# Five weight sums of each phase's first group on GpSimd, running sums between slab sums, another load order, and attention from the second token half

### Which function is being tuned?

```python
x = x + 0.5 * ffn(layernorm(x))
x = x + attn(layernorm(x))
x = x + 0.5 * ffn(layernorm(x))

def ffn(x):                       # weights 8192 x 4096 and 4096 x 4096
    x12 = einsum('bsk,mk->bsm', x, w12) + b12
    x1, x2 = split(x12, 2, axis=-1)
    return einsum('bsm,nm->bsn', silu(x1) * x2, w3) + b3

def attn(h):                      # H = 32, KV = 8, D = 128, within one token
    q, k, v = h @ Wq, h @ Wk, h @ Wv
    q, k = rope(q), rope(k)       # the same position for all heads of a token
    k, v = repeat(k, 4), repeat(v, 4)
    scores = einsum('bshd,bstd->bsht', q, k) / sqrt(D)
    return einsum('bsht,bstd->bshd', softmax(scores), v) @ Wo
```

### What does the change do?

GpSimd, which until now only issued transfers, makes the five weight sums of each phase's first group (g_sum), between its transfers, counted by a semaphore of its own (cg); VectorE makes those of all other groups. VectorE interleaves the first group's running sums (v_add) with the slab sums (v_slabs_ln, v_transition), and makes the two halves of slab 6 apart. The first group's fifth product is no longer copied by ScalarE. The matmuls that spread the reciprocal deviation over the partitions run after position 0 of the second group instead of after position 6 of the first. At the start the weight blocks are requested between the input's pieces, the squares' matmuls follow the sums' in pairs, and position 2 of group 0 runs between input pieces. Attention takes the tiles of the second token half first; two of the slab subtractions after it go to GpSimd inside the loop, position 0 of the output projection's first group runs in quarters within the last blocks, position 2 right after, and the last three blocks share the output copies two and two between ScalarE and VectorE instead of three and one.

The diff, cut to its core:

```diff
+FIRST = {1: 1, 2: 2, 4: 3, 6: 4, 3: 5, 5: 6}
 def VP(G, n):
-    return VBASE[G] + n
+    return VBASE[G] + (FIRST.get(n, n) if index(G) == 0 else n)
+def done(G, pos):
+    if G in (0, 72) and pos in (1, 2):
+        return 7 * G + 4 - pos
+    return 7 * G + pos + 1
+def nsum(G, n):
+    if index(G) == 0:
+        return 5 * PHASE[G] + n
+    return 5 * (G - PHASE[G] - 1) + n
+def order_sum(G, pos):
+    return {2: 1, 4: 2, 3: 3}.get(pos, pos - 1) if G == 0 else pos - 1
 def mtile(G):
@@ -339,6 +363,28 @@
         PL = {AP: 16, QQ: 32, CM: 48, CP: 64}
         PM = {QQ: 16, CM: 32}
+        def wait_sums(e, G, n):
+            e.wait_ge(cg if index(G) == 0 else cd, nsum(G, n))
+        def sum_of(q):
+            return {2: (0, 2, ALU.add), 3: (3, 1, ALU.add), 4: (0, 1, ALU.add),
+                    5: (3, 0, ALU.subtract), 6: (2, 1, ALU.subtract)}[q % 7]
+        def ring_free(e, q):
+            if q >= RING:
+                e.wait_ge(pd, done(*divmod(q - RING, 7)))
+        def g_sum(g, G, pos):
+            q = 7 * G + pos
+            i0, i1, op = sum_of(q)
+            wait_w(g, G, i0)
+            wait_w(g, G, i1)
+            ring_free(g, q)
+            g.tensor_tensor(wcb[:, q % RING], wblk(G, i0), wblk(G, i1), op).then_inc(cg, 1)
         def g_first_x(g):
             g.dma_start(out=ide[:, :], in_=idem[:, :]).then_inc(cstg, 16)
@@ -347,6 +393,8 @@
                 for sl, kh, th in RAW[2 * (n // 4):2 * (n // 4) + 2]:
                     g.dma_start(out=slab[sl][:, 4 * (n % 4):4 * (n % 4) + 4, :],
                                 in_=xv[kh, n % 4, :, :, half(th)]).then_inc(lx[n], 16)
+            for pos in (2, 4, 3, 5, 6):
+                g_sum(g, 0, pos)
         def g_store_hidden(g, ph):
             for i in range(15):
@@ -364,6 +412,8 @@
                 g.wait_ge(pd, 7 * Gl + n + 1)
                 g.dma_start(out=slab[sl][:, 0:15, :], in_=xp[PLANE[sl], :, 0:15, :]
                             ).then_inc(pl[sl], 16)
+            for pos in (2, 3, 4, 5):
+                g_sum(g, Gl + 1, pos)
         def g_results(g, ph):
@@ -429,8 +480,12 @@
                     g.wait_ge(pd, 7 * G + 4)
                     load_plane(4, 0)
                     load_plane(4, 1)
+                    g_sum(g, G + 1, 2)
                     store(G, 2)
+                    g_sum(g, G + 1, 3)
                     store(G, 3)
+                    for pos in (4, 5, 6):
+                        g_sum(g, G + 1, pos)
                     continue
                 store(G, 0)
                 store(G, 1)
@@ -488,11 +544,22 @@
                     g.dma_start(out=mB[:, :], in_=maskB[:, :]).then_inc(msk, 16)
         def g_attention(g):
+            O = first(OO)
+            g_sum(g, O, 2)
             for i in (0, 1):
                 g.wait_ge(qst[i], 16 * 24)
-            for n in range(4, 8):
-                g.wait_ge(mvt, 2 * (n - 4) + 2)
-                g.dma_start(out=atile(n), in_=qkvD[n]).then_inc(atl[n % 4], 16)
+            for m in range(4, 8):
+                g.wait_ge(mvt, 2 * (m - 4) + 2)
+                g.dma_start(out=atile(m), in_=qkvD[TILES[m]]).then_inc(atl[m % 4], 16)
+                if m < 7:
+                    g_sum(g, O, m - 1)
+            g.wait_ge(sav, sum(ACTS[:8]))
+            g.wait_ge(vav, 32 - sum(ACTS[:8]))
+            for h in (0, 1):
+                g.tensor_tensor(slab[1][:, hs(h), :], slab[1][:, hs(h), :], slab[5][:, hs(h), :],
+                                ALU.subtract).then_inc(gs, 1)
+            g_sum(g, O, 6)
@@ -520,23 +587,26 @@
             def early(G):
                 if G >= 2:
-                    sy.wait_ge(cd, 5 * (G - 2) + 5)
+                    wait_sums(sy, G - 2, 5)
                     sy.wait_ge(ca, 2 * (G - 2) + 2)
                 load(G, 0)
                 load(G, 1)
-            early(0)
-            for G in range(NG):
-                if G == 0:
-                    sy.wait_ge(lx[4], 32)
-                if G >= 1:
-                    sy.wait_ge(cd, 5 * (G - 1) + 4)
-                    sy.wait_ge(ca, 2 * (G - 1) + 1)
+            load(0, 0)
+            sy.wait_ge(lx[3], 32)
+            load(0, 2)
+            sy.wait_ge(lx[6], 32)
+            load(0, 1)
+            sy.wait_ge(lx[7], 32)
+            load(0, 3)
+            early(1)
+            for G in range(1, NG):
+                wait_sums(sy, G - 1, 4)
+                sy.wait_ge(ca, 2 * (G - 1) + 1)
                 load(G, 2)
                 load(G, 3)
-                if G == 0:
-                    sy.wait_ge(lx[7], 32)
                 if index(G) == 0 and PHASE[G] in PM:
@@ -558,20 +628,17 @@
             if pos < 2:
                 t.wait_ge(ca, 2 * G + pos + 1)
             else:
-                t.wait_ge(cd, 5 * G + pos - 1)
+                wait_sums(t, G, order_sum(G, pos))
             if pos == 0 and G >= 2:
                 t.wait_ge(vp, VP(G - 2, 10))
             if pos in (2, 3):
-                t.wait_ge(sc, SCB[G] + pos - 1)
+                t.wait_ge(sc, 2 * G + pos - 1)
             if pos == 5 and G >= 1:
                 t.wait_ge(vp, VP(G - 1, 7))
             if pos == 6:
-                if index(G) == 0:
-                    t.wait_ge(sc, SCB[G] + 3)
-                else:
-                    t.wait_ge(vp, VP(G, 6))
-            if ph in LNN and index(G) == 1 and pos < 2:
-                t.wait_ge(arb, 2 * LNN[ph] + pos + 1)
+                t.wait_ge(vp, VP(G, 6))
+            if ph in LNN and index(G) == 1 and pos == 4:
+                t.wait_ge(arb, 2 * LNN[ph] + 2)
...
         def t_first(t):
             t.wait_ge(cv, 3)
...
-                block(u)
-            t.wait_ge(ast, 2)
+            def blocks(p):
+                th = 1 - p // 4
+                t.wait_ge(lx[p], 32)
+                for u in (2 * p, 2 * p + 1):
+                    sl = RAW[u // 8 * 2 + u % 2][0]
+                    cg = u % 8 // 2
+                    for c in range(4):
+                        mm = t_stat(t, th, slab[sl][:, 4 * cg + c, :], u % 8 == 0 and c == 0,
+                                    u % 8 == 7 and c == 3)
+                    mm.then_inc(pst0, 1)
+                for u in (2 * p, 2 * p + 1):
+                    t.wait_ge(sq0, u + 1)
+                    for c in range(4):
+                        mm = t_stat(t, 2 + th, sqs(u)[:, 512 * c:512 * c + 512],
+                                    u % 8 == 0 and c == 0, u % 8 == 7 and c == 3)
+                    mm.then_inc(pst0, 1)
+            for p in range(4):
+                blocks(p)
+            t.wait_ge(ast, 1)
             t_spread(t, stf, 1, 0)
             t_ready(t, 0, 0)
             for cg in range(4):
                 t.wait_ge(ts, cg + 1)
                 t_mms(t, 0, 0, 4 * cg, 4 * cg + 4)
-            for u in range(8, 16):
-                block(u)
-            t.wait_ge(ast, 4)
+            blocks(4)
+            blocks(5)
+            t_halves(t, 0, 2)
+            blocks(6)
+            blocks(7)
+            t.wait_ge(ast, 3)
             t_spread(t, stf, 0, 0)
             t_ready(t, 0, 1)
             for cg in range(4):
@@ -720,14 +795,24 @@
             NB = 16
             t.wait_ge(cstg, 16)
             t.wait_ge(msk, 32)
-            t.wait_ge(vp, VP(last(QQ), 10))
-            t.wait_ge(axq, 1)
+            t.wait_ge(vp, VP(last(QQ) - 1, 10))
+            def quarter(pos, c):
+                if c == 0:
+                    t_ready(t, first(OO), pos)
+                if c in (0, 8):
+                    t.wait_ge(gs, c // 8 + 1)
+                t_mms(t, first(OO), pos, c, c + 4)
             for k in range(NB + 3):
                 if k < NB:
                     n = k // 2
                     a = Y[:, 6144 * (n % 4):6144 * (n % 4) + 6144]
                     if k % 2 == 0:
                         t.wait_ge(atl[n % 4], 48 + 16 * (n // 4))
+                    if k in (0, 4):
+                        t.wait_ge(axq, k // 4 + 1)
                     if k >= 2:
                         t.wait_ge(vsub, k - 1)
                     t.matmul(ps_s[:, k % 2, :], mA[:, :], mB[:, :], start=True, stop=False,
...
+                if b == 0:
+                    t.wait_ge(vp, VP(last(QQ), 10))
+                if k == NB:
+                    t.wait_ge(vsub, NB)
+                    quarter(0, 0)
                 if 0 <= b < NB:
                     t.wait_ge(vnrm, b + 1)
                     if b >= 1:
...
                     if b >= 1:
-                        t.wait_ge(sav, 3 * b)
-                        t.wait_ge(vav, b)
+                        t.wait_ge(sav, sum(ACTS[:b]))
+                        t.wait_ge(vav, 4 * b - sum(ACTS[:b]))
                     for i in range(4):
                         for j in range(4):
                             rows = slice(32 * j, 32 * j + 32)
@@ -773,8 +865,15 @@
                                           ptb[rows, b % 2, 128 * i:128 * i + 128],
                                           start=True, stop=True, tile_position=(32 * j, 0))
```

(209 more changed lines are left out.)

113 lines of the change are left out of this document (45 added, 68 removed).

### What does the profiler show before the change?

The page is one execution under the profiler, slowest core; times in us unless marked ns, Lnnn a source line. Parts: engine busy times, 40 slices in busy tenths (PEclk is TensorE's granted clock), DMA queues, the critical chain, the costliest instruction groups (busy, mean ns, idle before and its releaser), DMA issues.

```text
span 3579.6 us, 48061 instructions; the slowest of 8 cores (3572.0 to 3579.6 us)
## 1 busy us (share of the span) xinstructions
PE 3440.3 (96%) x16360; PEld 1545.5 (43%) x16360; DVE 2769.5 (77%) x2592; ACT 1090.3 (30%) x1211; POOL 413.5 (12%) x735
## 2 busy tenths in 40 slices
PE   5999999999999989999997999989999999989999
PEld 1444444443444434444444444434444444434444
DVE  3887787777878787777777878778788778787776
ACT  4222222222444431221225333432222222223332
POOL 1000000000222210000001222210000000011111
PEclk8999999999999999999995999999999999999999
DMA  9566666667888866655655587874554554578775
GB/s 186 158 180 188 190 176 184 197 179 240 275 262 279 272 237 213 208 189 188 206 188 200 204 276 266 285 266 171 197 180 173 200 182 174 194 260 283 268 251 181
DMA packets 138782, 770.26 MB, mean 215 GB/s; under 512 B 20843, under 2 KB 29040, under 8 KB 66352
## 3 DMA queue, kind: packets, MB, share of 16 engines
q1 hardware_dynamic: 78624, 570.51, 48.0%
q0 software_dynamic: 59920, 196.69, 17.9%
HBM read 681.44 MB, written 94.11 MB: 217 GB/s over the span
## 4 chain that ended last, share of the span: by engine, by line
PE 88%; DMA 4%; DVE 4%; issue 3%; ACT 1%; POOL 0%; DVEq 0%; another core or an unknown queue 0%; ACTq 0%; POOLq 0%
PE ps L580 86%; DMA T<-xp 3%; DMA T<-xT 1%; DVE Y L1051 1%; DVE wcb L1032 1%; PE ps L587 1%; ACT T L986 0%; DVE tmp L1067 0%; PE ps_s L738 0%; POOL T L348 0%; PE ps_o L771 0%; ACT Y L828 0%; DVE smb L1321 0%; PE ps L607 0%; DMA outT<-xr 0%
## 5 line engine op out<-in xcount | busy, mean ns | idle before, releaser
L580 PE MATMUL ps<-T,wcb 128*128 128x512 bf16 x8704 | 1930.1, 381 | 26.9 <-DMA T<-xp 18.5
L1032 DVE TENSOR_TENSOR wcb<-wst 128x2048 bf16<-128x2048 f32 x680 | 1544.8, 2285 | 12.5 <-DMA wst<-w_t 11.4
L580 PE MATMUL ps<-Y,wcb 128*128 128x512 bf16 x6528 | 1438.8, 380 | 27.6 <-DVE Y L1051 25.7
L580 PEld LDWEIGHTS ps<-T,wcb 128*128 128x128 bf16 x8704 | 849.2, 98 | 1073.8 <-issue 75.5
L580 PEld LDWEIGHTS ps<-Y,wcb 128*128 128x128 bf16 x6528 | 638.3, 98 | 806.3 <-issue 43.5
L905 ACT ACTIVATE sbuf<-ps 128x512 f32<-128x512 f32 x278 | 165.4, 595 | 1726.3 <-PE ps L580 1632.8
L793 ACT ACTIVATE wcb<-wst 128x2048 bf16<-128x2048 f32 x272 | 517.4, 1903 | 97.5 <-PE ps L580 48.4
L1157 DVE TENSOR_TENSOR sbuf<-sbuf,ps 128x512 f32<-128x512 f32 x130 | 89.4, 688 | 263.7 <-PE ps L580 263.7
L1139 DVE TENSOR_TENSOR sbuf<-sbuf,ps 128x512 f32<-128x512 f32 x136 | 93.4, 687 | 194.6 <-PE ps L580 194.6
L879 ACT ACTIVATE lnw<-xr 128x512 bf16<-128x512 f32 x120 | 75.3, 627 | 348.5 <-DVE xr L1207 188.8
L1161 DVE TENSOR_TENSOR sbuf<-sbuf,ps 128x512 f32<-128x512 f32 x136 | 93.4, 687 | 93.8 <-PE ps L580 93.7
(11 more groups left out here) (105 smaller groups left out, 1404.6 us busy)
## 6 DMA issues: line engine op xcount, KB each, us to landing
wst<-w_t SPq DMA_DIRECT2D x384, 1024.0 KB, 10.6
wst<-wq_t SPq DMA_DIRECT2D x64, 1024.0 KB, 7.7
wst<-wo_t SPq DMA_DIRECT2D x64, 1024.0 KB, 11.9
xr<-xT POOLq DMA_DIRECT2D x64, 256.0 KB, 5.0
x1T<-xr POOLq DMA_DIRECT2D x64, 256.0 KB, 6.8
wst<-wk_t SPq DMA_DIRECT2D x16, 1024.0 KB, 9.2
wst<-wv_t SPq DMA_DIRECT2D x16, 1024.0 KB, 7.7
xr<-x1T POOLq DMA_DIRECT2D x64, 256.0 KB, 4.6
```

The costliest lines, as they stand in the source:

```text
L580: mm = t.matmul(bank(G, k), wcb[:, q % RING, c, :], slab[k][:, c, :], start=(c == 0 and pos in (0, 1, 4, 5)), stop=(c == 15), skip_group_c ...
L1032: v.tensor_tensor(wcb[:, q % RING], wblk(G, i0), wblk(G, i1), op).then_inc(cd, 1)
```

### What were the times without the change?

| What | Value |
|---|---|
| Time, median of 3 | 3584.14 us (3581.07 to 3584.56) |
| Profiled execution: time / span of its slowest core | 3581.13 us / 3579.6 us |
| TensorE busy | 3440.3 us (96%) |
| VectorE busy | 2769.5 us (77%) |
| ScalarE busy | 1090.3 us (30%) |
| GpSimd busy | 413.5 us (12%) |
| DMA, mean over the span | 215 GB/s |
| TensorE's share of the chain that ended last | 88% |
| Granted TensorE clock, mean of the cores | 0.977 to 0.980 |

### What was predicted before the run?

TensorE was taken to bound the steady groups, waiting for VectorE at the start, phase borders and attention. Terms: 18 + 9 + 8 - 13 = 22 us less, 3562 us, 8 in 10 between 3545 and 3582.

### Faster or slower?

Slower: a run takes 1.2% more time than it did.

| | Before | After |
|---|---|---|
| Time, median | 3584.14 us | 3626.97 us |
| Ratio to before, 95% interval | | 1.012 [1.0107, 1.0134] |
| Span of the profiled execution | 3579.6 us | 3625.2 us |
| TensorE busy | 3440.3 us | 3451.8 us |
| VectorE busy | 2769.5 us | 2807.4 us |

The change makes the kernel slower by 1.2%, some 43 us.

The account below looks back on a forecast made before the run.

Parts of the forecast that it names:

- the charge for contention: GpSimd's own time, with late sums and VectorE already busy in attention: 10 us charged for attention, 3 us for the rest.
- GpSimd's price of a sum: Each weight sum on GpSimd taken as one to three times VectorE's 2.285 us, so 2.3 to 7 us.
- The border gain of 18 us: Four plain borders and attention's exit: about half of TensorE's 36 us of waits on slab and layer-norm sums back.
- The start, 9 us: Group 1 starts without reciprocal wait and spread, one position moves ahead of the last input, less weights compete: about 9 us.
- Attention, 8 us: The 4.29 us wait on slab subtractions goes and two positions move into or right behind the loop: about 8 us.
- The strongest other side: GpSimd and VectorE exclude each other while either reads: softmax loop stalls 40 us, 27 us gained elsewhere, 3597 us; slower 0.08.
- The steady groups: Over the steady groups the kernel is bound by TensorE, and the change leaves those alone.

### Why was the prediction wrong?

**The main cause.** GpSimd's weight sums and slab subtractions read two SBUF operands each. A VectorE instruction with two SBUF operands that comes beside one waits until it has ended, at some places until several in a row have, whether or not anybody needs the sum yet. With the same GpSimd work replaced by memsets, which take at least as long but read nothing, the kernel took 3560.5 us; with the reads it takes 3627.0 us. By the medians the reads cost 66 us. Without them the change gained some 21 us on the kernel before (ratio 0.9941, interval 0.9922 to 0.9961). The clearest instance is an add of two lnw tiles, the input of the layer norm's sums, that usually takes 0.42 us and took 12.95 us, until the third of three GpSimd sums ended; TensorE idled 10.45 us behind it, and its next eight matmuls took 3.33 us instead of 1.90, at a granted clock of 0.55.

This is what the Trainium skill states in "SBUF — State Buffer", section "Who interferes with whom": a VectorE instruction with two SBUF inputs contends with a GpSimd instruction that reads SBUF, not with one that only writes. The trace agrees in both halves: 12.95 us against reads and 0.43 us against memsets. A VectorE add with one operand in PSUM kept its 0.69 us beside a GpSimd sum, and none of the 680 of its kind took longer.

**The step that failed: the charge for contention.** The forecast charged 10 us in attention and 3 us elsewhere, 13 in all, and treated sums made ahead of a border as off the path. The measured price is 66 us. A sum's result was indeed never late for TensorE (10.4 us of waits came with the longer memset chains), but the sum stops VectorE as a bystander, and VectorE is on the path at each border: TensorE's waits on the layer norm's sums (tile lnw) went from 10.7 to 39.5 us, and those on the normalised softmax block (tile pb) from 2.7 to 23.5 us.

**GpSimd's price of a sum** was taken as 2.3 to 7 us. It is 4.51 us undisturbed, 4.83 us on average, twice VectorE's 2.285 us. That was right, and by itself it cost TensorE no wait. A slab subtraction of double length took 8.17 us on average. The Trainium skill, "GPSIMD Engine Reference", section "Engine selection", puts two-input work on GpSimd at about twice VectorE's time. The weight sums agree; for the slab subtractions in bf16, at 8.17 us against 2.29 us, the measurement, 3.6 times, decides.

**The border gain of 18 us.** The forecast took as won half of the 36 us for which TensorE had waited on slab sums and the layer norm's sums. That was too large in part, even without contention. With memsets in place of GpSimd's work the projections gained 7.8 us and the second hidden phase 7.0 us, but both output phases lost, 3.4 and 3.8 us, and TensorE waited there, 10.4 us in all, for the GpSimd writes. With the start and attention, 35 us were forecast as gains, and some 21 came. In the changed kernel the waits on slab sums stayed at 25.0 us (25.7 before).

**The start, 9 us.** The forecast had TensorE no longer wait for the layer norm's reciprocal before group 1, and one position run ahead of the last input. The wait for the reciprocal did go and TensorE no longer waited ahead of the matmuls that spread it. But VectorE's two centring adds, 4.5 us before, took 12.03 us beside GpSimd's sums, and the start and first hidden phase lost 5.9 us. Without GpSimd's reads they gained 5.5 us, under two thirds of the term.

**Attention, 8 us.** The forecast had the wait on the slab subtractions go and two positions move into or behind the loop. The wait fell from 4.29 to 1.69 us and a position moved into the loop. Without reads attention and the output projection gained 7.4 us, close to the term, though the whole output projection is in that figure; with them they lost 16.6 us.

**The strongest other side** that the forecast gave, 3597 us, named the right mechanism, mutual exclusion of the two engines, but put it in the softmax loop alone, at 40 us, and gave all of the rest as gained. The reads cost 24 us in attention and the output projection, and 42 us in the other five stretches together. The chance of slower was set at 0.08 with the mechanism in plain view: that was too small for a change whose first act is to start up a second reader beside a busy VectorE.

**The steady groups** were said to be left alone, and are: 96 matmuls of a group take 20.83 us before and after.

**Is the reordering worth something alone?** With all sums and subtractions back on VectorE and the rest of the change kept, the kernel took 1.0017 times the time before (interval 1.0005 to 1.003), no gain. So the some 21 us that the kernel with memsets gains hang on VectorE being rid of the sums. How much a better placement of them in VectorE's order would bring wasn't tried.

### What carries over to other kernels?

An idle engine isn't free capacity if its reads hold up the busy one. Before moving work to GpSimd, list VectorE's instructions of that stretch with two SBUF operands: each may take as long as the whole run of GpSimd instructions beside it (here up to 13.22 us instead of 0.42). Those with a PSUM operand kept their time here. To find out what such a move costs before building the rest, replace the moved instructions by memsets of about the same length: the difference is the price of the reads (here 66 us), and what is left is about what the move could bring without them (here some 21 us).

### What was not expected of the hardware?

The hold outlasts one instruction. VectorE's add waited through three GpSimd sums in a row at the border to the projections (12.95 us) and at the one to the second hidden phase (13.22 us). With each sum cut into four instructions, a VectorE instruction waited at these two borders through twelve (15.12 and 15.09 us), although each piece took only about 1.2 us. In attention one product (tile pb) waited from 1918.38 to 1926.33 us, through the rest of one GpSimd sum and the whole of the next, with 0.5 us between the two. It isn't always so. In the first phase, where VectorE had long adds in a row, the two took turns and GpSimd waited too (timelines of VectorE before, then of VectorE and of GpSimd after):

```profile
82.02 4.50 DVE L1041 TENSOR_TENSOR T<-T,mb 128x4096 bf16<-128x4096 bf16 x2
```

```profile
80.03 12.03 DVE L1154 TENSOR_TENSOR T<-T,mb 128x4096 bf16<-128x4096 bf16 x2 [2.85 <-ACT mb L898]
91.98 8.79 DVE L1167 TENSOR_TENSOR Y<-T 128x4096 bf16<-128x4096 bf16 x2
```

```profile
78.88 17.54 POOL L387 TENSOR_TENSOR wcb<-wst 128x2048 bf16<-128x2048 f32 x3 [3.54 <-DMA wst<-w_t]
```

Two long adds were through by 92.06 us, before GpSimd's third sum ended at 96.42. Three sums took 17.54 us, 5.85 us each, and the longest of all 30 took 6.57 us, which is 4.51 us and most of a 2.29 us VectorE instruction. With the sums cut into four, the same two adds took 5.76 us instead of 12.03, as VectorE got in between the pieces, and three sums took GpSimd 30.42 us instead of 17.54. The Trainium skill, "SBUF — State Buffer", section "SBUF: two separate sides", says of these pairs of instructions that whichever starts first has the shared ports for the whole instruction. The turns in the first phase fit that; VectorE's wait through three sums goes beyond one instruction. What decides between the two was not isolated.
